# A feed-forward layer by pairs of tiles, its second product as seven block products

## The chip, the cores and the metric

The kernel runs on the 8 cores of one Trainium2 chip, each with its own eighth of the rows and no exchange between them. The metric is the device time in microseconds of the slowest core. Engines are called as in the profile: PE multiplies matrices, DVE is VectorE, ACT is ScalarE, POOL is GpSimd, SP only issues transfers.

## The reference

For x of 32 x 2048 rows of D = 1024:

```python
a = layernorm(x)
u = gamma * (a @ W_in.T + b_in)
h[t] = exp(lambda_log) * h[t-1] + u[t]
x1 = x + layernorm(h @ W_out.T + b_out + a)
q  = quant_act(x1)                       # per row: round(x * 127 / max|x|)
hh = gelu(q @ ternary(w1).T)             # H = 4096
y  = x1 + layernorm(quant_act(hh) @ ternary(w2).T)
```

Weights w1 and w2 are rounded to -1, 0, 1 times one scale each, and activations to integers up to 127 in size times a scale per row.

## The kernel before, in words

Each core has 8192 rows: NT = 64 tiles of 128 rows. Phase one, the first quarter of the span, works in 16 blocks of 512 rows: layernorm, product with W_in, scan along the rows, product with W_out, store to a scratch array (aoscr); beside it the weights are made ternary in FP8 (w1q, w2q).

Phase two, the feed-forward part, is what changes. It goes tile by tile in a written order on each engine, and semaphores are the only coupling. For a tile t:

- POOL loads x and aoscr again (`load_xa`); DVE adds them up and takes mean and variance (`residual`), POOL works out 1/sqrt (`stats2`, `stats3`), ACT applies it (`ln1_again`, `ln2`), DVE makes the residual row and its statistics (`r2_of`).
- ACT subtracts the mean (`centre`), DVE takes the largest value and the scales (`scale3`), ACT scales and rounds with a magic constant (`round3`), DVE takes the constant off again (`quant3`), SP transposes the tile by a DMA (`transpose_qd`).
- PE does layer one, `ffn1`, L542: 4 chunks of 16 matmuls into three PSUM buffers psh. ACT takes each chunk through gelu into hb, L968. DVE takes the maximum of each chunk (`max_h`, L741) and the scale (`scale4`), ACT rounds two halves (`round4`, L976), DVE takes the constant off (`quant4`, L765), SP transposes both halves (`transpose_qh`).
- PE does layer two, `ffn2`, L562: 64 matmuls into psf. DVE takes its statistics (`stats_f`), POOL works out the factors (`statsf`), ACT applies them (`ln4`, L984), DVE adds the residual row (`out`), POOL stores (`store_y`).

PE runs layer one of tile s and then layer two of tile s-2, so two tiles lie between a tile's two layers. A matmul of layer two multiplies a 128 x 128 block of activations, held in PE as weights, with 512 columns of w2q; 32 blocks of H and two halves of the columns make the 64.

## Time and profile before

| what | value |
|---|---|
| device time, three runs | 2478.06, 2478.35 (median), 2553.6 us |
| span of the profiled execution, slowest core (core 1) | 2453.2 us |
| time of the runs near it | 2478.35 us, 25.15 us above that span |
| span of the fastest core (core 2) | 2417.3 us |
| PE busy | 2344.0 us, 96% of the span |
| DVE, ACT, POOL busy | 1542.0, 1331.2 and 590.1 us (63%, 54%, 24%) |
| chain of waits: PE's share | 82%, of it psh L542 35% and psf L562 35% |

The profiled execution has no time listed of its own beside its span; the median of the runs stands for it. The span runs from the first to the last instruction of a core, and the time includes what lies around it. The chain of waits follows the work that ended last back to its releasers. An engine's busy time is its share only; what bounds a stage is read from what its instructions wait for.

### The profile page before, as it was taken

To read this page: it belongs to the slowest core of one execution; us is meant where nothing else is said; L and a number is where in the kernel's file an instruction comes from. 1 tells how busy PE (TensorE), PEld (TensorE's weight loads), DVE (VectorE), ACT (ScalarE), POOL (GpSimd) and SP (SyncE) were. 2 spreads that over 40 slices of the span, in tenths; PEclk is the share of its full clock that TensorE was granted. 3 is DMA by queue.
4 is the path that set the end of the run, shared out by engine and by line. 5 is a ranking of instruction groups with operands and counts; after the bars stand their busy time and mean duration, and the time that the engine had idled before them with its cause. 6 is when DMAs were issued, how large, how long until landed. Compare 5 with 4: busy or idle time off the path is not lost.

```text
span 2453.2 us, 34434 instructions; the slowest of 8 cores (2417.3 to 2453.2 us)
## 1 busy us (share of the span) xinstructions
PE 2344.0 (96%) x10756; PEld 1270.9 (52%) x10756; DVE 1542.0 (63%) x2325; ACT 1331.2 (54%) x1223; POOL 590.1 (24%) x1157
## 2 busy tenths in 40 slices
PE   5998999988799999999999999999999999999997
PEld 4787777767544444444444444444444444444443
DVE  4244776677676666666666666666666666666652
...
GB/s 262 253 206 226 218 265 276 188 191 206 122 139 97 99 116 106 106 95 112 112 108 95 96 118 106 108 95 112 107 113 95 96 116 107 108 95 111 92 72 43
DMA packets 401397, 330.54 MB, mean 135 GB/s; under 512 B 341440, under 2 KB 341568, under 8 KB 401216
## 3 DMA queue, kind: packets, MB, share of 16 engines
...
## 4 chain that ended last, share of the span: by engine, by line
PE 82%; DMA 7%; DVE 4%; issue 3%; ACT 3%; POOL 1%; ACTq 0%; DVEq 0%; POOLq 0%; SPq 0%
PE psh L542 35%; PE psf L562 35%; PE psu L514 7%; PE psa L495 3%; DMA xr<-x 3%; DMA wst<-w2T 3%; DMA wi_stg<-winT 1%; PE psh L562 1%; PE pst L482 1%; ACT gu L864 1%; ACT stg L870 1%; DVE yT L600 1%; DVE bn L586 1%; DVE w2q L621 0%; DVE w2q L624 0%
## 5 line engine op out<-in xcount | busy, mean ns | idle before, releaser
L542 PE MATMUL psh<-w1q,qdT 128*128 128x512 fp8e4 x4096 | 897.9, 380 | 11.0 <-ACT hb L968 5.6
L562 PE MATMUL psf<-w2q,qhT 128*128 128x512 fp8e4 x3968 | 866.5, 379 | 0.0
L968 ACT ACTIVATE hb<-psh,zerov,g 128x1024 f32<-128x1024 f32 x256 | 308.0, 1205 | 648.7 <-PE psh L542 648.7
L542 PEld LDWEIGHTS psh<-w1q,qdT 128*128 128x128 bf16 x4096 | 401.5, 98 | 497.3 <-issue 17.3
L562 PEld LDWEIGHTS psf<-w2q,qhT 128*128 128x128 bf16 x3968 | 387.9, 98 | 468.5
L741 DVE TENSOR_REDUCE mxh<-hb 128x1 f32<-128x1024 f32 x256 | 310.3, 1213 | 124.5 <-ACT hb L968 124.4
L514 PE MATMUL psu<-lnT,winTr 128*128 128x512 f32 x1024 | 258.5, 414 | 34.9 <-ACT gu L864 30.8
L976 ACT ACTIVATE y<-hb,magic,a 128x2048 f16<-128x2048 f32 x128 | 261.1, 2087 | 45.2 <-DVE a L753 43.1
L495 PE MATMUL psa<-woutTr,yT 128*128 128x512 f32 x1024 | 263.5, 413 | 0.0
L514 PEld LDWEIGHTS psu<-lnT,winTr 128*128 128x128 f32 x1024 | 206.3, 203 | 84.2 <-issue 40.3
L773 DVE BATCH_NORM_STATS2 bnf<-psf 128x6 f32<-128x512 f32 x62 | 43.4, 699 | 324.9 <-PE psf L562 324.8
L495 PEld LDWEIGHTS psa<-woutTr,yT 128*128 128x128 f32 x1024 | 199.6, 200 | 39.6
L600 DVE TENSOR_TENSOR_SCAN yT<-lamx,yT,gu 128x512 fp32r<-128x512 f32 x96 | 120.2, 1277 | 83.6 <-ACT gu L864 82.6
L864 ACT ACTIVATE gu<-psu,gbv,vecst 128x512 f32<-128x512 f32 x128 | 99.4, 777 | 129.8 <-PE psu L514 82.3
L765 DVE TENSOR_SCALAR qh<-y 128x2048 bf16<-128x2048 f16 x128 | 88.9, 695 | 49.1 <-ACT y L976 49.1
L953 ACT ACTIVATE cb<-r,nm 128x1024 f32<-128x1024 f32 x64 | 73.4, 1148 | 84.5 <-POOL nm L343 84.5
L482 PE MATMUL pst<-identt,xr 128*128 128x128 f32 x512 | 74.8, 294 | 45.8 <-DMA identt<-ident 18.6
L334 POOL TENSOR_SCALAR ve<-mv 128x1 f32<-128x1 f32 x64 | 36.6, 572 | 326.2 <-DVE mv L712 326.2
L877 ACT ACTIVATE ao<-psa,zerov 128x1024 f32<-128x1024 f32 x64 | 71.3, 1115 | 70.2 <-PE psa L495 70.2
L316 POOL TENSOR_SCALAR ve<-mv 128x1 f32<-128x1 f32 x64 | 16.3, 254 | 382.6 <-DVE mv L697 382.6
L351 POOL TENSOR_TENSOR gsq<-g 128x1 f32<-128x1 f32 x64 | 12.3, 193 | 398.0 <-DVE mvf L778 398.0
L280 POOL TENSOR_SCALAR ve<-mv 128x1 f32<-128x1 f32 x64 | 47.6, 744 | 249.0 <-DVE mv L592 248.5
...
## 6 DMA issues: line engine op xcount, KB each, us to landing
...
xr<-x POOLq DMA_DIRECT2D x60, 512.0 KB, 11.0
...
```

What stands on the lines that cost most here:

```text
L482: mm = t.transpose(pst[hf][:, 128 * r:128 * (r + 1)], xr[ta % 4][:, 128 * k:128 * (k + 1)], ident[:])
L495: mm = t.matmul(psa[ta % 2][:, 512 * hf:512 * (hf + 1)], yT3[:, k, 128 * tt:128 * (tt + 1)], woutT3[:, k, 512 * hf:512 * (hf + 1)], start= ...
L514: mm = t.matmul(psu[c % 2][:], winT4[:, k, j, :], lnT3[:, j, :], start=(j == 0), stop=(j == DT - 1))
L542: mm = t.matmul(psh[q % 3][:, 512 * hf:512 * (hf + 1)], qdT3[ta % 2][:, j, :], w1q3[:, j, 1024 * c + 512 * hf:1024 * c + 512 * (hf + 1)], ...
L562: mm = t.matmul(pf[:, 512 * hf:512 * (hf + 1)], qhT3[ta % 2][:, i, :], w2q3[:, i, 512 * hf:512 * (hf + 1)], start=(i == 0), stop=(i == HT ...
L600: v.tensor_tensor_scan(yT3[:, k, :], lamx[:, k:k + 1].to_broadcast([128, TA]), gu[c % 2][:], init, op0=ALU.mult, op1=ALU.add).then_inc(s_y)
L741: v.tensor_reduce(mxh[:, c:c + 1], hb[:, 1024 * c:1024 * (c + 1)], axis=AX.X, op=ALU.max, apply_absolute_value=True).then_inc(s_mh)
L765: v.tensor_scalar(qh[:, sl], y16[:, sl], -MAGIC, None, op0=ALU.add).then_inc(s_qh)
L864: a.activation(gu[c % 2][:], psu[c % 2][:], AF.Identity, bias=gbv[:, k:k + 1], scale=vecs[:, DT + k:DT + k + 1]).then_inc(s_gu)
L953: a.activation(cb[:], r2[t % 6][:], AF.Identity, bias=nm3[:, i:i + 1], scale=1.0).then_inc(s_c)
L968: a.activation(hb[:, 1024 * c:1024 * (c + 1)], psh[q % 3][:], AF.Gelu, bias=zerov[:], scale=g3[:, t % 4:t % 4 + 1]).then_inc(s_gel)
L976: a.activation(y16[:, sl], hb[:, sl], AF.Identity, bias=magic[:], scale=a4[:, t % 2:t % 2 + 1]).then_inc(s_y16)
```

## The change

Phase two goes by pairs of tiles. Pair 0 has the plain product (128 matmuls), the 31 others a product of 2 x 2 blocks in seven products of 16 matmuls in place of eight. With a11, a12 (first tile, first and second half of H) and a21, a22 (second tile), and the four quarters b11 to b22 of w2q, the activations give the sums s1 = a21 + a22, s2 = s1 - a11, s3 = a11 - a21, s4 = a12 - s2 (DVE, fp16, 2048 columns each) and the weights t1 = b12 - b11, t2 = b22 - t1, t3 = b22 - b12, t4 = b21 - t2 (DVE, FP8, once, in the first three slots; tw1, tw2, tw4 and, in place, b12). The products go into four PSUM banks P1, P3 (psA) and P2, P5 (psB); two copies by ACT (`copy1`, `copy5`) and two additions by DVE (`p3_add`, `c22_add`) combine them.

A slot s of PE is layer one of tile 2s, and then the seven products of pair s-1 with the four chunks of layer one of tile 2s+1 between them. psh has two buffers in place of three. Quantised activations stay in one fp16 buffer q16 (before: two bf16 buffers qd beside it) and in hb itself. The layernorm work of a tile loses both ACT passes: DVE multiplies and adds in one instruction on the raw rows, and the addition of b_out goes to POOL (`add_bo`). Factors of two tiles are worked out together by POOL in eight instructions in place of five per tile.

```diff
+            def transpose_q3(t):
                 s.wait_ge(s_qd, t + 1)
                 if t >= 2:
                     s.wait_ge(s_h, 4 * (t - 1))
-                s.dma_start_transpose(qdT3[t % 2], qd[t % 2][:]
-                                      ).then_inc(qdT_ld[t % 2], 16)
...
+                s.dma_start_transpose(qdT3[t % 2], q16[:]).then_inc(qdT_ld[t % 2], 16)
...
+            def transpose_a11(p):
+                s.wait_ge(s_qh, 4 * p + 1)
+                if p >= 1:
+                    w2_done(p - 1, 1)
+                    sums_done(p - 1)
+                s.dma_start_transpose(a11_3, y16(0, 0)).then_inc(a11_ld, 16)
...
+            for p in range(NP):
+                transpose_a11(p)
+                if p + 1 < NP:
+                    transpose_q3(2 * p + 2)
+                    transpose_q3(2 * p + 3)
+                transpose_a12(p)
+                transpose_a21(p)
+                transpose_a22(p)
...
-            def ffn1(ta):
-                t.wait_ge(qdT_ld[ta % 2], 16 * (ta // 2 + 1))
+            def w1_chunk(ta, c):
+                if c == 0:
+                    t.wait_ge(qdT_ld[ta % 2], 16 * (ta // 2 + 1))
+                q = 4 * ta + c
+                if q >= 2:
+                    t.wait_ge(s_gel, q - 1)
+                mm = None
...
+                for k in range(KH):
+                    mm = t.matmul(bank, act[:, k, :], wt[:, k, :],
+                                  start=(first and k == 0), stop=(k == KH - 1),
+                                  skip_group_check=True)
...
+            def w2(p):
+                nxt = 2 * (p + 1) + 1
+                t.wait_ge(a11_ld, 16 * (p + 1))
+                t.wait_ge(s_t4, 2 * p - 1)
+                product(P1, a11_3, b11, True).then_inc(s_w2)
+                if p + 1 < NP:
+                    w1_chunk(nxt, 0)
+                t.wait_ge(s_ssum, 4 * (p - 1) + 2)
+                if p == 1:
+                    t.wait_ge(s_tw, 1)
+                t.wait_ge(s_t4, 2 * p)
+                product(P5, a21_3, tw1_3, True).then_inc(s_w2)
+                if p + 1 < NP:
+                    w1_chunk(nxt, 1)
+                t.wait_ge(s_ssum, 4 * (p - 1) + 3)
+                if p == 1:
+                    t.wait_ge(s_tw, 2)
+                t.wait_ge(s_cp1, p)
+                product(P2, s2_3, tw2_3, False).then_inc(s_w2)
+                if p + 1 < NP:
+                    w1_chunk(nxt, 2)
+                t.wait_ge(a12_ld, 16 * (p + 1))
+                product(P1, a12_3, b21, False).then_inc(s_w2)
+                if p + 1 < NP:
+                    w1_chunk(nxt, 3)
+                if p == 1:
+                    t.wait_ge(s_tw, 4)
+                t.wait_ge(s_p3, p)
+                product(P2, s3_3, b12, False).then_inc(s_w2)
+                t.wait_ge(s_ssum, 4 * p)
+                product(P3, s4_3, b22, False).then_inc(s_w2)
+                t.wait_ge(s_c22, p)
+                product(P2, a22_3, tw4_3, False).then_inc(s_w2)
...
-            for s in range(NT + 2):
-                if s < NT:
-                    ffn1(s)
+            for s in range(NP + 1):
+                if s < NP:
+                    w1(2 * s)
+                if s < 2:
+                    w1(2 * s + 1)
+                if s == 1:
+                    w2_plain()
                 if s >= 2:
-                    ffn2(s - 2)
+                    w2(s - 1)
...
+            def resid(t):
...
                 v.wait_ge(s_ab, t + 1)
-                v.wait_ge(s_l1b, t + 1)
-                v.tensor_tensor(ab[i][:], ab[i][:], lb[i][:], op=ALU.add).then_inc(s_at)
+                v.wait_ge(r_ld[j], 16 * (t // 8 + 1))
+                v.scalar_tensor_tensor(ab[i][:], R[j][:], rstd1[:, t:t + 1], ab[i][:],
+                                       op0=ALU.mult, op1=ALU.add).then_inc(s_at)
...
+                v.wait_ge(s_rs2, t + 1)
+                v.scalar_tensor_tensor(R[j][:], ab[i][:], rstd2[:, j:j + 1], R[j][:],
+                                       op0=ALU.mult, op1=ALU.add).then_inc(s_r2)
...
+                v.wait_ge(a21_ld, 16 * (p + 1))
+                v.wait_ge(s_w2, 7 * (p - 1) + 5)
+                v.tensor_tensor(s3[:], a11[:], a21[:], op=ALU.subtract).then_inc(s_ssum)
...
+            def sum_s1(p):
+                v.wait_ge(a22_ld, 16 * (p + 1))
+                v.wait_ge(s_ssum, 4 * (p - 1) + 1)
+                v.tensor_tensor(a21[:], a21[:], a22[:], op=ALU.add).then_inc(s_ssum)
...
+            def sum_s2(p):
+                v.wait_ge(s_ssum, 4 * (p - 1) + 2)
+                v.wait_ge(s_w2, 7 * (p - 1) + 3)
+                v.tensor_tensor(s2[:], a21[:], a11[:], op=ALU.subtract).then_inc(s_ssum)
...
+            def sum_s4(p):
+                v.wait_ge(s_ssum, 4 * (p - 1) + 3)
+                v.wait_ge(a12_ld, 16 * (p + 1))
+                v.wait_ge(s_w2, 7 * (p - 1) + 6)
+                v.tensor_tensor(s4[:], a12[:], s2[:], op=ALU.subtract).then_inc(s_ssum)
...
+            def p3_add(p):
+                v.wait_ge(s_w2, 7 * p + 3)
+                v.wait_ge(s_cp5, p)
+                v.wait_ge(s_t4, 2 * p - 1)
+                v.tensor_tensor(P3, P2, s5[:], op=ALU.add).then_inc(s_p3)
+
+            def c22_add(p):
+                v.wait_ge(s_w2, 7 * p + 5)
+                v.tensor_tensor(P5, P2, s5[:], op=ALU.add).then_inc(s_c22)
...
             def out(t):
                 v.wait_ge(s_t4, t + 1)
-                v.tensor_tensor(t4[t % 2][:], t4[t % 2][:], r2[t % 6][:],
-                                op=ALU.add).then_inc(s_out)
+                v.tensor_tensor(R[t % 8][:], t4[:], R[t % 8][:], op=ALU.add).then_inc(s_out)
+
+            def w2_sum(dst, x, y, c):
+                return v.tensor_tensor(dst[:, 4 * c:4 * c + 4, :], x[:, 4 * c:4 * c + 4, :],
+                                       y[:, 4 * c:4 * c + 4, :], op=ALU.subtract,
+                                       saturate=False)
+
+            def build_t1():
+                v.wait_ge(s_u, DT * NBLK)
+                v.wait_ge(s_tern, 2 * NCH)
+                for c in range(3):
+                    w2_sum(tw1_3, b12, b11, c)
...
+            for s in range(NP + 2):
+                a, na, oa = 2 * s, 2 * (s + 1), 2 * (s - 2)
+                run, prep, done = s < NP, s + 1 < NP, s >= 2
+                late = 2 <= s <= NP
+                if done:
+                    stats_f(oa + 1)
+                if prep:
+                    resid(na)
+                if run:
+                    max_h(a, 0)
+                if prep:
+                    resid(na + 1)
+                if run:
+                    max_h(a, 1)
+                if late:
+                    sum_s3(s - 1)
+                    sum_s1(s - 1)
+                if done:
+                    out(oa)
+                if run:
+                    max_h(a, 2)
+                if late:
+                    sum_s2(s - 1)
+                if prep:
+                    r2_of(na)
+                if run:
+                    max_h(a, 3)
+                    scale4(a)
+                if done:
+                    out(oa + 1)
+                if prep:
+                    r2_of(na + 1)
+                if late:
+                    sum_s4(s - 1)
+                if run:
+                    max_h(a + 1, 0)
+                if prep:
+                    max3(na)
+                if run:
+                    quant4(a, 0)
+                if prep:
+                    max3(na + 1)
                     scale3(s + 1)
...
+                if run:
+                    max_h(a + 1, 1)
+                    quant4(a, 1)
+                if late:
+                    p3_add(s - 1)
+                if prep:
+                    quant3(na)
+                if run:
+                    max_h(a + 1, 2)
+                if prep:
+                    quant3(na + 1)
+                if run:
+                    max_h(a + 1, 3)
+                    scale4(a + 1)
+                if s == 0:
+                    build_t1()
+                if s == 1:
+                    build_t2()
+                    build_t4()
+                if s == 2:
+                    build_t3()
+                if late:
+                    c22_add(s - 1)
+                if run:
+                    quant4(a + 1, 0)
+                    quant4(a + 1, 1)
+                if 1 <= s <= NP:
...
+            def round3(t):
+                a.wait_ge(s_a3, t // 2 + 1)
                 if t >= 1:
-                    a.wait_ge(s_q16, t)
-            def round3(t):
-                a.wait_ge(s_m3, 4 * t + 4)
-                if t >= 1:
-                    a.wait_ge(s_qd, t)
-                a.activation(q16[:], cb[:], AF.Identity, bias=magic[:],
-                             scale=a3[:, t % 2:t % 2 + 1]).then_inc(s_q16)
+                    a.wait_ge(qdT_ld[(t - 1) % 2], 16 * ((t - 1) // 2 + 1))
+                a.activation(q16[:], R[t % 8][:], AF.Identity, bias=magic[:],
+                             scale=a3[:, t % 4:t % 4 + 1]).then_inc(s_q16)
...
+            def copy1(p):
+                a.wait_ge(s_w2, 7 * p + 1)
+                a.wait_ge(s_t4, 2 * p)
+                a.copy(P2, P1).then_inc(s_cp1)
+
+            def copy5(p):
+                a.wait_ge(s_w2, 7 * p + 2)
+                if p >= 2:
+                    a.wait_ge(s_c22, p - 1)
...
+            def add_bo(t):
+                i = t % 2
+                if t == 0:
+                    g.wait_ge(bo_ld, 16)
+                g.wait_ge(ab_ld[i], 16 * (t // 2 + 1))
+                g.tensor_tensor(ab[i][:], ab[i][:], bo[:], op=ALU.add).then_inc(s_ab)
...
+            for s in range(NP + 2):
+                na, oa = 2 * (s + 1), 2 * (s - 2)
+                if s >= 2:
+                    statsf(s - 2)
+                if s + 1 < NP:
+                    stats2(na)
+                    stats2(na + 1)
+                if s >= 2:
+                    store_y(oa)
+                if s + 1 < NP:
+                    stats3(na)
+                if s >= 2:
+                    store_y(oa + 1)
+                if s + 1 < NP:
+                    stats3(na + 1)
+                if s + 2 < NP:
+                    load_ab(na + 2)
+                    load_ab(na + 3)
+                    load_x_again(na + 2)
+                    load_x_again(na + 3)
+                    add_bo(na + 2)
+                    add_bo(na + 3)
```

On PE in the middle of phase two, before (psh is layer one, psf layer two):

```order
L562 MATMUL psf<-w2q,qhT 128x512 x64
L542 MATMUL psh<-w1q,qdT 128x512 x64
L562 MATMUL psf<-w2q,qhT 128x512 x64
L542 MATMUL psh<-w1q,qdT 128x512 x64
L562 MATMUL psf<-w2q,qhT 128x512 x64
```

And in the changed program, one slot:

```order
L639 MATMUL psh<-w1q,qdT 128x512 x64
L652 MATMUL psA<-w2q,a 128x512 x16
L639 MATMUL psh<-w1q,qdT 128x512 x16
L652 MATMUL psB<-tw,a 128x512 x16
L639 MATMUL psh<-w1q,qdT 128x512 x16
L652 MATMUL psB<-tw,s 128x512 x16
L639 MATMUL psh<-w1q,qdT 128x512 x16
L652 MATMUL psA<-w2q,a 128x512 x16
L639 MATMUL psh<-w1q,qdT 128x512 x16
L652 MATMUL psB<-w2q,s 128x512 x16
L652 MATMUL psA<-w2q,s 128x512 x16
L652 MATMUL psB<-tw,a 128x512 x16
```

The 64 and 64 of a tile have become 64 in one piece and eleven pieces of 16 (psA and psB are the seven products, tw the prepared weights, s the sums).

ACT there, one tile before (cb is `centre`, q `round3`, lb the two layernorm passes, y `round4`, t `ln4`):

```order
L960 ACTIVATE q<-cb,magic,a 128x1024
L968 ACTIVATE hb<-psh,zerov,g 128x1024
L939 ACTIVATE lb<-xb,nb,rstd 128x1024
L968 ACTIVATE hb<-psh,zerov,g 128x1024 x2
L945 ACTIVATE lb<-ab,nb,rstd 128x1024
L976 ACTIVATE y<-hb,magic,a 128x2048 x2
L953 ACTIVATE cb<-r_1,nm 128x1024
L968 ACTIVATE hb<-psh,zerov,g 128x1024
```

And the changed ACT in the middle of a slot (L1196 is `centre`, L1227 `copy1`, L1213 gelu, L1220 `round4`, L1233 `copy5`, L1203 `round3`):

```order
L1196 ACTIVATE R<-R,nm 128x1024
L1227 COPY psB<-psA 128x512
L1196 ACTIVATE R<-R,nm 128x1024
L1213 ACTIVATE hb<-psh,zerov,g 128x1024
L1220 ACTIVATE hb<-hb,magic,a 128x2048
L1233 COPY s<-psB 128x512
L1213 ACTIVATE hb<-psh,zerov,g 128x1024
L1220 ACTIVATE hb<-hb,magic,a 128x2048
L1203 ACTIVATE q<-R,magic,a 128x1024
L1213 ACTIVATE hb<-psh,zerov,g 128x1024
L1203 ACTIVATE q<-R,magic,a 128x1024
L1213 ACTIVATE hb<-psh,zerov,g 128x1024
```

The lb rows are gone; `round3` of the next pair's second tile, the second L1203, now stands ahead of the slot's last gelu.

DVE from the last maximum of a tile on, before (cl to g is `scale4`, r `r2_of`, qh `quant4`, the last row `stats_f`):

```order
L741 TENSOR_REDUCE mxh<-hb 128x1 x2
L747 TENSOR_REDUCE cl<-mxh 128x1
L749 RECIPROCAL iv<-cl 128x1
L753 TENSOR_SCALAR a<-iv 128x1
L757 TENSOR_SCALAR g<-cl,sw 128x1
L705 TENSOR_TENSOR r_1<-lb,xb 128x1024
L707 BN_STATS bn<-r_1 128x6
L708 BN_STATS bn<-r_1 128x6
L712 BN_AGGR mv<-bn 128x2
L765 TENSOR_SCALAR qh<-y 128x2048 x2
L773 BN_STATS bnf<-psf 128x6
```

And in the changed program at the end of a slot:

```order
L888 TENSOR_REDUCE mxh<-hb 128x1
L897 TENSOR_REDUCE cl<-mxh 128x1
L900 RECIPROCAL iv<-cl 128x1
L903 TENSOR_SCALAR g<-cl,sw 128x1
L908 TENSOR_SCALAR a<-iv 128x1
L946 TENSOR_TENSOR psB<-psB,s 128x512
L913 TENSOR_SCALAR hb<-hb 128x2048 x2
L956 BN_STATS bnf<-psA 128x6
L957 BN_STATS bnf<-psA 128x6
L961 BN_AGGR mvf<-bnf 128x2
L956 BN_STATS bnf<-psB 128x6
```

The addition into psB (`c22_add`), for which PE's last product of the slot waits, stands behind `scale4` of the second tile; the statistics of both tiles follow behind the last `quant4`.

## Rows read from the trace of the kernel before

**Rows 1.** Cores: span of the slowest and its mean clock.

```profile
core 1: 2453.2 us, clock 0.973
```

**Rows 2.** Windows: stretch, length, busy us and count of PE, PEld, DVE, ACT, POOL, clock, DMA, GB/s.

```profile
709.00:2404.00 1695.00, 1695.00 (x7855) 768.40 (x7853) 1100.73 (x1763) 892.86 (x671) 368.94 (x842) 1.00 0.45 103
```

**Rows 3.** Page, groups: count, busy us, mean ns, idle before.

```profile
L542 PE MATMUL psh<-w1q,qdT 128*128 128x512 fp8e4 x4096 | 897.9, 380 | 11.0 <-ACT hb L968 5.6
L562 PE MATMUL psf<-w2q,qhT 128*128 128x512 fp8e4 x3968 | 866.5, 379 | 0.0
```

**Rows 4.** Timeline of PE: start us, busy us, what.

```profile
652.61 7.08 PE L542 MATMUL psh<-w1q,qdT 128*128 128x512 fp8e4 x32
691.99 10.52 PE L542 MATMUL psh<-w1q,qdT 128*128 128x512 fp8e4 x48 [2.63 <-DMA qdT<-qd]
708.85 13.98 PE L562 MATMUL psf<-w2q,qhT 128*128 128x512 fp8e4 x64
...
1219.94 13.98 PE L542 MATMUL psh<-w1q,qdT 128*128 128x512 fp8e4 x64
1233.76 13.98 PE L562 MATMUL psf<-w2q,qhT 128*128 128x512 fp8e4 x64
```

**Rows 5.** Timeline of DVE in the middle of phase two.

```profile
1203.32 1.23 DVE L690 TENSOR_TENSOR ab<-ab,lb 128x1024 f32<-128x1024 f32 x1 [0.17 <-DVE ab L687]
...
1206.23 1.19 DVE L741 TENSOR_REDUCE mxh<-hb 128x1 f32<-128x1024 f32 x1
1207.70 1.22 DVE L741 TENSOR_REDUCE mxh<-hb 128x1 f32<-128x1024 f32 x1 [0.28 <-ACT hb L968]
...
1209.62 0.15 DVE L753 TENSOR_SCALAR a<-iv 128x1 f32<-128x1 f32 x1 [0.17 <-DVE iv L749]
...
1212.87 0.69 DVE L765 TENSOR_SCALAR qh<-y 128x2048 bf16<-128x2048 f16 x1
...
1220.21 0.70 DVE L773 BATCH_NORM_STATS2 bnf<-psf 128x6 f32<-128x512 f32 x1 [5.33 <-PE psf L562]
...
1221.81 1.19 DVE L717 TENSOR_REDUCE mx<-cb 128x1 f32<-128x1024 f32 x1
```

**Rows 6.** Timeline of ACT there.

```profile
1209.93 4.08 ACT L976 ACTIVATE y<-hb,magic,a 128x2048 f16<-128x2048 f32 x2 [0.65 <-DVE a L753]
1215.37 1.15 ACT L953 ACTIVATE cb<-r,nm 128x1024 f32<-128x1024 f32 x1 [1.36 <-POOL nm L343]
...
1224.82 1.20 ACT L984 ACTIVATE t<-psf,B,A 128x1024 f32<-128x1024 f32 x1
1225.90 1.23 ACT L960 ACTIVATE q<-cb,magic,a 128x1024 f16<-128x1024 f32 x1
```

**Rows 7.** One line's view, the 64 transposes of `transpose_qd` (L449).

```profile
DMA to landing us min/median/max: 3.1/5.0/7.4
```

**Rows 8.** Timeline of DVE and POOL in phase one; last row of phase two.

```profile
392.09 3.64 DVE L600 TENSOR_TENSOR_SCAN yT<-lamx,yT,gu 128x512 fp32r<-128x512 f32 x3
392.29 1.10 POOL L280 TENSOR_SCALAR ve<-mv 128x1 f32<-128x1 f32 x1 [1.65 <-DVE mv L592]
393.54 1.37 POOL L284 TENSOR_TENSOR rstd<-ve,mhalf 128x1 f32<-128x1 f32 x1
...
1206.49 0.24 POOL L316 TENSOR_SCALAR ve<-mv 128x1 f32<-128x1 f32 x1 [5.47 <-DVE mv L697]
```

**Rows 9.** Timeline, the end of the span.

```profile
2435.78 0.70 DVE L773 BATCH_NORM_STATS2 bnf<-psh 128x6 f32<-128x512 f32 x1 [7.14 <-PE psh L562]
...
2437.62 0.19 POOL L351 TENSOR_TENSOR gsq<-g 128x1 f32<-128x1 f32 x1 [7.77 <-DVE mvf L778]
...
2439.52 0.26 POOL L369 TENSOR_SCALAR B<-mvf,A 128x1 f32<-128x1 f32 x1 [0.17 <-POOL A L365]
...
2441.24 1.23 DVE L782 TENSOR_TENSOR t<-t,r 128x1024 f32<-128x1024 f32 x1 [3.78 <-ACT t L984]
2443.02 0.64 POOL L385 DMA_DIRECT2D y<-t  x1 [3.24 <-DVE t L782]
```

680 lines of the change are left out of this document (362 added, 318 removed).

## The prediction, made before the run

> **What bounds the kernel now.** I read the cores first: the slowest ran 2453.2 us at a mean clock of 0.973 [rows 1]. The windows then show that in phase two PE is busy for all of 1695 us, at clock 1.00, while DVE is busy 1100.73 us (65%) and ACT 892.86 us (53%) of it [rows 2]. The groups say what fills PE: layer one and layer two, 4096 and nearly as many matmuls, with 11.0 and 0.0 us of idle time before them [rows 3]. Their mean of 380 ns is that of overlapping records; the price of one is a difference of starts, 1233.76 - 1219.94 = 13.82 us for 64, so 0.2159 us each [rows 4]. A pair of tiles takes 256 x 0.2159 = 55.3 us. Phase two begins at 652.61, with a few stalls until layer two starts at 708.85 [rows 4]; from there PE never waits. So fewer matmuls are worth their full price, as long as nothing else takes longer than PE. That condition is the whole question.
>
> **What goes.** 31 pairs lose 16 matmuls each: 496 x 0.2159 = 107 us. PE alone would then need 240 x 0.2159 = 51.8 us per slot. ACT loses four layernorm passes of a pair and gains two short copies; at 53% busy this costs nothing by itself.
>
> **What comes to DVE.** Per slot four additions of 2048 fp16 columns, two of 512 into PSUM; four additions of 1024 leave (b_out goes to POOL, two adds become one). No row has an fp16 addition of two tensors. The bounds: 0.69 us, the one-source fp16 pass of the same width, and 2.46 us, twice the f32 addition of 1024 [rows 5]. I take 1.23 us: two fp16 columns in the time of one f32 column. The Trainium skill, VectorE: DVE Perf Modes, section "The perf-mode tier table", gives 1224 ns for such an addition in SBUF; by it the sum would be the same, and no row here shows it. DVE's list then adds up to about 41 of 51.8 us. By load it fits; in its written order it need not.
>
> **The loop through one slot.** DVE, ACT and POOL wait for each other in a fixed order, so I walked one slot, from the moment the scale of the second tile is ready (`scale4`, t = 0) to the same moment a slot later. Prices are starts to next starts: a maximum 1.13, its 1.22 less the 0.09 by which records of one engine overlap, `resid` and `r2_of` 2.9 each, from 1203.32 to 1206.23; statistics 1.6, from 1220.21 to 1221.81; `quant4` 0.69 [rows 5]; two roundings 4.08, `centre` 1.15, `ln4` 1.20, `round3` 1.23 [rows 6]; a gelu as `ln4`; a handover between engines 0.1 to 0.15.
> - To 5.0: two roundings on ACT, the last `quant4`. Beside it `c22_add` at 0.8, then PE's last product, so the next slot of PE begins at 4.3.
> - To 8.1: two `stats_f`, which all stand behind `quant4`.
> - To 16.1: `resid`, maximum, `resid` on DVE would end at 15.1. But POOL's eight small instructions start at 8.4; five took 2.16 us (2437.62 to 2439.78), so eight take 3.3 [rows 9]. In phase one such an instruction took 1.10 and 1.37 us beside scans of DVE, which read two tensors of SBUF, and 0.24 us beside none [rows 8]. The two `resid` additions read two as well, so I hold POOL until each ends: factors at 13.5, `ln4` 14.9, gelu 16.0, and the second maximum waits for it.
> - To 23.4: that maximum, s3, s1 (1.4 with its wait), `out` to 21.0; then `ln4` of the second tile, which t4's single buffer puts behind `out`, and the third gelu.
> - To 35.0: maximum, s2, `r2_of`, maximum, `scale4` 1.0, `out`, `r2_of`.
> - To 38.8: POOL's negated mean of the second tile, held by s4 (1.2 us) that DVE starts in the same moment, then `centre`, then the first gelu of the second tile, which stands behind both `centre`. PE's third chunk of that tile needs its PSUM buffer, 9 pieces of 3.454 us after PE's start, so at 35.4: PE waits 3.5 us here.
> - To 46.8 on DVE: maximum, two maxima of the residual rows, two `quant4`, five small scale instructions (1.1), maximum, `p3_add`, `quant3` 0.4.
> - To 51.9: the transpose of q16, 5.0 us to landing by the median [rows 7]. It is on the path now: q16 has one buffer, `round3` of the second tile waits for the landing, and the slot's last gelu stands behind it on ACT. Before, qd had two buffers and nobody waited.
> - To 56.5: `round3`, gelu, maximum, `scale4`.
>
> So the loop needs **56.5 us**, 4.7 more than PE's own work and 1.2 more than the pair took before. The saving of PE is spent waiting, most visibly for `c22_add` behind `scale4`. On SP nothing queues ahead of the transpose on this path: a11's is issued at about 41.9, before it, and a12's waits behind it but is wanted only in the next slot. There is a second, shorter loop through PE itself: its start, the walk to the gelu at 38.8, and the six pieces that follow, 6 x 3.454 = 20.7; it gives 53.4.
>
> **One-off parts.** Layer one begins at about 654 (two prepared tiles in place of one) and slot 0 ends near 690, against 691.99 for the same point before [rows 4], since PE stalled there too. In slot 1 DVE starts late behind `build_t1`: 4 x 2048 FP8 columns, priced as f32 at 2.3 us each, 9 us; the gelu that PE's seventh chunk needs comes 33.6 us into the slot in place of 20.7, so the slot takes 55.3 + 12.9 = 68 us and ends at 758. t2 and t4, 18 us more, lie beside the plain products. In slot 2 `build_t3` stands ahead of `c22_add` and PE's fifth product waits for it: 9.1 + 3.5 + 0.6 = 13.2 us over a slot. FP8 additions could cost half (two columns at a time), which would give back about 10 us, or nothing less. The last pair has nothing to hide behind: 32 us for seven products with the waits between them, then 10.6 us of statistics, factors, two `ln4` and two `out`, and as before 10.7 us from the end of the last `out` to the end of the span (2453.2 less 2442.5) [rows 1, 9]: 53 us.
> Sum: 758 + 13.2 + 30 L + 53.1 = 824.5 + 30 L. With L = 56.5 the span is 2519.5 us, 66 above 2453.2. The profiled execution has no other time; the median of the runs shown stands 25.15 us above its span, which I add: **2545 us**, 2.7% above 2478.35. Break-even is L = 54.3; 2% either way (about what a measurement of this kernel can tell from no change) means L below 52.6 or above 55.9.
>
> **Rivals.**
> - *The waits fit beside PE; faster.* The transpose lands in its shortest time, 3.1 [rows 7], and POOL is not held at the two places (1.0 and 1.1 us): L = 52.5, and below it PE's 51.8 decides. 824.5 + 30 x 52.5 + 25.15 = 2425, by PE alone 2404. For it: q16's transpose may stand alone on the DMA engines; against: the loads of the next pair, 2 MB, go out just before it. It decides if the loop is below 52.6.
> - *Half of it; no change.* The transpose at 3.1 and the held POOL: L = 54.7, 2491 us.
> - *POOL's wide addition holds DVE; slower still.* `add_bo` reads two tensors for 1024 columns, twice a slot, while DVE does `quant4`, the scales and `quant3` on the loop. Priced at DVE's own 1.23 us [rows 5], +2.4: L = 58.9, 2617 us. The rows show only POOL held by DVE, never the reverse, since no wide POOL instruction is there [rows 8]. The Trainium skill, SBUF - State Buffer, section "Who interferes with whom", says that of a DVE instruction with two SBUF inputs and a GpSimd one that reads SBUF whichever is second waits for the whole of the first; by that rule, this rival is the case, and it speaks against the change.
> - *fp16 additions at the f32 rate.* 4 x 1.23 more on the loop: L = 61.4, 2692 us.
> - That the change doesn't do what it says: the order of PE shows the eleven pieces of 16, so this has no share.
>
> **Numbers.** Forecast 0.38 (its own range 2505 to 2580, 0.06 of it within 2%), faster rival 0.23, half of it 0.19, `add_bo` 0.15, fp16 rate 0.05. Faster by over 2%: 0.23. Within 2%: 0.19 + 0.06 = 0.25. Slower: 0.32 + 0.15 + 0.05 = 0.52. Cases of both signs hold most of the chance, so the range goes from PE's own bound, 2405, to the `add_bo` case, 2620; what it leaves out is the last rival and the tails, with the landing and fp16 bounds inside it.
>
> **What would show each step.** PE's time from one 64-piece of layer one to the next is the slot: 51.8 if only PE bounds it, 56.5 by the loop, nearly 59 with `add_bo`. PE should wait before the third chunk of the second tile (for a gelu) and before the last product (for `c22_add`, L946); ACT at `round3` (L1203) for a DMA; DVE's fp16 additions should take 1.2 us, and POOL's factors about 5 us. POOL's `add_bo` and DVE's `quant4` beside it, longer than 0.69 us, show the port. I would be wrong above all if the transpose landed much sooner than 5 us beside the loads, or if the two walks of ACT and DVE slipped past each other differently by 3 us in 56: then PE's 51.8 decides and the change gains 3%.

## The result and the profile after

The changed kernel took **2610.40 us** (median of 4 runs, 2601.87 to 2765.79), the kernel before 2478.20 us in the same session: a ratio of 1.0517, 95% interval 1.0464 to 1.0571. It is slower by 5%. The forecast was 2545 us, slower by 2.7%; the sign and the loop of waits were as forecast, several sizes were not, and 65 us were missing. Medians take in every execution, and ratios leave out those in which the cores of one die ran at a visibly lower clock.

| | before | after |
|---|---|---|
| median | 2478.20 us | 2610.40 us |
| profiled execution, its slowest core | 2453.2 us (core 1) | 2600.3 us (core 6), its time 2601.87 us |
| first matmul of layer one on that core | 652.61 us | 695.46 us |
| PE busy | 2344.0 us, 96% | 2323.1 us, 89% |
| DVE busy | 1542.0 us | 1754.2 us |
| steady slot (a pair of tiles) on PE | 55.3 us | 56.85 us |

Cores of the changed kernel, span and mean granted clock:

```profile
core 1: 2553.5 us, clock 0.960
...
core 6: 2600.3 us, clock 0.933
```

Where [rows 1] had 0.973, core 6 has 0.933. Next the windows of core 6 (columns as in rows 2), two blocks of phase one and the stretch of rows 2:

```profile
279.00:317.80 38.80, 37.99 (x161) 31.81 (x160) 25.61 (x30) 24.44 (x32) 11.62 (x17) 0.81 0.80 243
394.60:429.20 34.60, 33.05 (x161) 27.15 (x160) 25.10 (x30) 25.37 (x34) 13.52 (x16) 1.00 0.82 247
709.00:2404.00 1695.00, 1539.01 (x6924) 674.91 (x6923) 1243.85 (x1720) 728.49 (x577) 495.95 (x805) 0.97 0.41 99
```

In the stretch where PE had been busy for all of 1695 us [rows 2] it is busy for 1539.01; DVE went from 1100.73 to 1243.85, still 73%. No engine is full now, as in a loop of waits. The first two windows are the same work (161 matmuls) at clock 0.81 and at 1.00: 38.8 against 34.6 us.

The page's groups that answer to [rows 3], and two that wait (count, busy and mean ns, idle before):

```profile
L639 PE MATMUL psh<-w1q,qdT 128*128 128x512 fp8e4 x4096 | 921.9, 382 | 82.7 <-ACT hb L1213 71.5
L1203 ACT ACTIVATE q<-R,magic,a 128x1024 f16<-128x1024 f32 x64 | 79.4, 1240 | 226.4 <-DMA qdT<-q 133.2
L652 PE MATMUL psB<-tw,a 128*128 128x512 fp8e4 x992 | 242.4, 401 | 58.1 <-DVE psB L946 58.1
L433 POOL TENSOR_TENSOR ab<-ab,bo 128x1024 f32<-128x1024 f32 x64 | 151.2, 2379 | 74.2 <-DMA ab<-aoscr 59.3
```

Layer one waited 11.0 us before and waits 82.7 now, mostly for a gelu; the last product waits 58.1 us for `c22_add` (L946); `round3` on ACT waits 133.2 us for the landing of a transpose. The slot on PE:

```profile
1517.82 3.61 PE L652 MATMUL psB<-tw,a 128*128 128x512 fp8e4 x16 [1.75 <-DVE psB L946]
1521.27 10.52 PE L639 MATMUL psh<-w1q,qdT 128*128 128x512 fp8e4 x48
1532.39 3.61 PE L639 MATMUL psh<-w1q,qdT 128*128 128x512 fp8e4 x16 [0.60 <-ACT hb L1213]
1535.84 3.62 PE L652 MATMUL psA<-w2q,a 128*128 128x512 fp8e4 x16
1539.83 3.61 PE L639 MATMUL psh<-w1q,qdT 128*128 128x512 fp8e4 x16 [0.38 <-ACT hb L1213]
...
1554.98 3.61 PE L639 MATMUL psh<-w1q,qdT 128*128 128x512 fp8e4 x16 [1.17 <-ACT hb L1213]
...
1565.85 3.61 PE L652 MATMUL psB<-w2q,s 128*128 128x512 fp8e4 x16 [0.35 <-DVE psA L942]
1569.30 3.62 PE L652 MATMUL psA<-w2q,s 128*128 128x512 fp8e4 x16
1574.67 3.61 PE L652 MATMUL psB<-tw,a 128*128 128x512 fp8e4 x16 [1.75 <-DVE psB L946]
1578.12 4.05 PE L639 MATMUL psh<-w1q,qdT 128*128 128x512 fp8e4 x18
```

From 1521.27 to 1578.12 are 56.85 us for 240 matmuls, which need 51.8. Five waits of 0.35 to 1.75 us, none of them large, add up to 4.25 us; with some 0.16 us more at each restart (an estimate from the starts) they make up the difference of 5.05. On DVE and POOL in the same slot:

```profile
1557.86 1.21 DVE L856 TENSOR_REDUCE mx<-R 128x1 f32<-128x1024 f32 x1
1559.25 1.17 DVE L863 TENSOR_TENSOR cr<-mx,rstd 128x2 f32<-128x2 f32 x1 [0.17 <-DVE mx L856]
1560.52 2.20 DVE L866 TENSOR_SCALAR cl<-cr 128x2 f32<-128x2 f32 x1
1562.83 0.17 DVE L868 RECIPROCAL iv<-cl 128x2 f32<-128x2 f32 x1
```
```profile
1551.33 1.17 POOL L360 TENSOR_SCALAR nm<-mv 128x1 f32<-128x1 f32 x1 [1.85 <-DVE mv L852]
...
1558.04 4.66 POOL L433 TENSOR_TENSOR ab<-ab,bo 128x1024 f32<-128x1024 f32 x2 [1.99 <-DMA ab<-aoscr]
```

`cr` and `cl` work on two columns; `cr` reads two tensors, `cl` one. `cr` ends at 1560.42, where the first of the two additions of POOL ends (1558.04 + 2.35), and `cl` at 1562.72, where the second ends (1562.70). The maximum of 1024 columns that began at 1557.86 was not held. The factors of the scale come 3.0 us late, on the loop. This is the rival on `add_bo`. It goes the other way too: POOL's negated mean (L360), asked for beside the fp16 subtraction of `sum_s4`, takes 1.17 us in place of 0.24. The Trainium skill, SBUF - State Buffer, section "Who interferes with whom", says that a DVE instruction with two inputs in SBUF contends with a GpSimd one that reads SBUF, and that of DVE's instructions with one input `tensor_scalar` can contend too. The trace agrees: `cr` is of the first kind, `cl` of the second, and each ends with one of POOL's additions.

Finally the transpose of q16 (its line, then ACT):

```profile
DMA to landing us min/median/max: 3.0/3.2/8.2
```
```profile
1563.48 1.24 ACT L1203 ACTIVATE q<-R,magic,a 128x1024 f16<-128x1024 f32 x1 [3.11 <-DVE a L876]
1564.63 1.19 ACT L1213 ACTIVATE hb<-psh,zerov,g 128x1024 f32<-128x1024 f32 x1
1569.29 1.24 ACT L1203 ACTIVATE q<-R,magic,a 128x1024 f16<-128x1024 f32 x1 [3.47 <-DMA qdT<-q]
```

The median landing fell from 5.0 [rows 7] to 3.2 us; it was issued at 1566.16 and `round3` went on at 1569.29. It is on the loop all the same.

**Where the time went**, slowest core against slowest core of the two profiled executions, 147.1 us: the last block of phase one begins 29.1 us later (640.3 against 611.2); from there to layer one 13.8 us more (55.2 against 41.4); phase two 104.3 us more (1904.8 against 1800.6). In phase two, slot 1 costs 16.6 over 55.3, slot 2 27.6, the 29 slots after it 1.69 each or 49.1 together, the last pair and the end 11.4 (58.3 against 46.9). Slot 0 gives 0.4 back.

### The profile page after: what moved, and what is told of

It reads as the page before. It is cut to its first block, busy times and chain, and to the rows that moved or that the text cites. A ratio compares the mean times of both kernels' runs of the same rounds, so it can differ in the third digit from the quotient of the medians.

```text
span 2600.3 us, 33624 instructions; the slowest of 8 cores (2549.7 to 2600.3 us)
## 1 busy us (share of the span) xinstructions
PE 2323.1 (89%) x10260; PEld 1255.9 (48%) x10260; DVE 1754.2 (67%) x2367; ACT 1203.0 (46%) x1157; POOL 739.9 (28%) x1158
## 4 chain that ended last, share of the span: by engine, by line
DVE 35%; PE 21%; issue 19%; ACT 11%; DMA 8%; POOL 2%; DVEq 1%; ACTq 1%; SPq 0%; POOLq 0%
PE psu L613 8%; PE psa L594 6%; ACT hb L1220 4%; ACT hb L1213 4%; DMA qdT<-q 4%; DVE mxh L888 3%; DVE R L846 3%; DVE ab L832 3%; DVE cl L866 2%; PE psh L639 2%; DMA wst<-w2T 2%; DVE mx L856 2%; DVE bn L849 2%; PE psB L652 2%; DVE R L965 2%
## 5 line engine op out<-in xcount | busy, mean ns | idle before, releaser
L639 PE MATMUL psh<-w1q,qdT 128*128 128x512 fp8e4 x4096 | 921.9, 382 | 82.7 <-ACT hb L1213 71.5
L639 PEld LDWEIGHTS psh<-w1q,qdT 128*128 128x128 f16 x4096 | 398.1, 98 | 589.1 <-issue 127.4
L1213 ACT ACTIVATE hb<-psh,zerov,g 128x1024 f32<-128x1024 f32 x256 | 302.9, 1196 | 174.6 <-PE psh L639 174.5
L1220 ACT ACTIVATE hb<-hb,magic,a 128x2048 f16<-128x2048 f32 x128 | 267.4, 2089 | 78.9 <-DVE a L908 75.6
L652 PE MATMUL psB<-tw,a 128*128 128x512 fp8e4 x992 | 242.4, 401 | 58.1 <-DVE psB L946 58.1
L652 PE MATMUL psA<-w2q,a 128*128 128x512 fp8e4 x1056 | 241.2, 382 | 8.5 <-ACT t L1240 8.5
L1196 ACT ACTIVATE R<-R,nm 128x1024 f32<-128x1024 f32 x64 | 73.5, 1148 | 321.7 <-POOL nm L360 321.7
L652 PEld LDWEIGHTS psB<-tw,a 128*128 128x128 f16 x992 | 99.6, 102 | 195.2 <-issue 95.4
L1203 ACT ACTIVATE q<-R,magic,a 128x1024 f16<-128x1024 f32 x64 | 79.4, 1240 | 226.4 <-DMA qdT<-q 133.2
L433 POOL TENSOR_TENSOR ab<-ab,bo 128x1024 f32<-128x1024 f32 x64 | 151.2, 2379 | 74.2 <-DMA ab<-aoscr 59.3
L652 PEld LDWEIGHTS psA<-w2q,a 128*128 128x128 f16 x1056 | 103.8, 98 | 135.6 <-issue 12.8
L913 DVE TENSOR_SCALAR hb<-hb 128x2048 f16<-128x2048 f16 x128 | 87.8, 688 | 91.9 <-ACT hb L1220 91.9
L652 PE MATMUL psB<-w2q,s 128*128 128x512 fp8e4 x496 | 113.4, 382 | 24.6 <-DVE w2q L968 16.6
```

Of the source, the lines that this page charges most:

```text
L433: g.tensor_tensor(ab[i][:], ab[i][:], bo[:], op=ALU.add).then_inc(s_ab)
L639: mm = t.matmul(psh[q % 2][:, 512 * hf:512 * (hf + 1)], qdT3[ta % 2][:, j, :], w1q3[:, j, 1024 * c + 512 * hf:1024 * c + 512 * (hf + 1)], ...
L652: mm = t.matmul(bank, act[:, k, :], wt[:, k, :], start=(first and k == 0), stop=(k == KH - 1), skip_group_check=True)
L913: v.tensor_scalar(y16(t, hf), y16(t, hf), -MAGIC, None, op0=ALU.add).then_inc(s_qh)
L1203: a.activation(q16[:], R[t % 8][:], AF.Identity, bias=magic[:], scale=a3[:, t % 4:t % 4 + 1]).then_inc(s_q16)
L1213: a.activation(hb[t % 2][:, 1024 * c:1024 * (c + 1)], psh[q % 2][:], AF.Gelu, bias=zerov[:], scale=g3[:, t % 4:t % 4 + 1]).then_inc(s_gel)
```

## The experiments

"Slot" below is the median over the eight cores of the mean of the 28 slots from slot 3 to slot 30 (slot 31, which prepares no further pair, takes 52 us on core 6); for the changed kernel it is 57.15 us, in which a few slots longer than the 56.85 above are contained. "The stretch before layer one" goes from PE's start of the last block of phase one to its first matmul of layer one, as the mean of the cores.

**The kernel before, once more** (no edit).

> The kernel before once more, for the part that both kernels share. In the first trace its 16 blocks of phase one took 34.4 us each at the full clock and 38.8 us in the first blocks of core 1, which ran at about 0.82; in the changed kernel every core had 3 to 8 such slow blocks, and layer one began 2 to 56 us later than before. Theory A, the granted clock of phase one varies from run to run whatever the kernel: layer one begins anywhere from 617 to 680 us on the 8 cores here too, and the span moves with it. Rival, the changed kernel itself brings the low clock: here layer one begins at 617 to 653 us again and the span of the slowest core is within 5 us of 2453.

2451.57 us, slowest core 2450.0. Layer one began at 618 to 650 us over the cores, in the first trace at 617 to 653. That is what the rival said, not the theory; how far it goes is taken up below, under layer one's start. The stretch before layer one took 38.6 us (39.4 in the first trace, 52.5 in the changed kernel).

**No addition of b_out** (left out of the computation).

```diff
-g.tensor_tensor(ab[i][:], ab[i][:], bo[:], op=ALU.add).then_inc(s_ab)
+g.tensor_scalar(ve2[:, i:i + 1], zerov[:], 0.0, None, op0=ALU.add).then_inc(s_ab)
```

> The changed kernel without the addition of b_out on GpSimd (it is left out; a one-column instruction keeps the semaphore). A slot of PE now takes 56.85 us. Theory A, GpSimd's two wide additions hold two small instructions of VectorE, 1.2 and 2.2 us in place of 0.2, on the loop: without them the slot takes 53.9 us, 30 slots give 88 us back. Rival, the two are long for another reason (their form, two columns wide): they stay long, the slot stays 56.9.

2497.24 us (a second execution took 2622.12); slot **54.38 us**, 2.8 less than 57.15. DVE on core 0:

```profile
1522.35 0.17 DVE L864 TENSOR_TENSOR cr<-mx,rstd 128x2 f32<-128x2 f32 x1 [0.17 <-DVE mx L857]
1522.62 0.17 DVE L867 TENSOR_SCALAR cl<-cr 128x2 f32<-128x2 f32 x1
```

Both at 0.17 us again. Over all cores and these slots the two had medians of 0.94 and 2.20 us in the changed kernel, 2.8 us over this: the slot lost the whole of it. The stretch before layer one became 48.8 us in place of 52.5.

**Two q16 buffers** (the room comes from s5, which is laid into s2).

```diff
-q16 = sb("q16", [128, D], F16)
+q16 = [sb(f"q16_{i}", [128, D], F16) for i in range(2)]
...
-                if t >= 1:
-                    a.wait_ge(qdT_ld[(t - 1) % 2], 16 * ((t - 1) // 2 + 1))
...
+                if t >= 2:
+                    a.wait_ge(qdT_ld[t % 2], 16 * (t // 2))
...
             def copy5(p):
-                a.wait_ge(s_w2, 7 * p + 2)
+                a.wait_ge(s_w2, 7 * p + 3)
+                a.wait_ge(s_ssum, 4 * p)
```

> The changed kernel with two buffers q16, so that round3 of the second tile no longer waits for the first tile's transpose; s5 lies in s2's memory to make room, and its copy waits for the third product. Theory A, that wait of 3.46 us on ScalarE is on the loop: the slot falls from 56.85 to 53.4 us. Rival, another wait ends at nearly the same time (PE's own loop through the first gelu of the second tile): the slot stays above 55.5. The port theory says that the two small scale instructions stay at 1.2 and 2.2 us here.

2457.68 us; slot **53.38 us**, 3.8 less. PE on core 7 keeps two waits:

```profile
1524.82 3.61 PE L639 MATMUL psh<-w1q,qdT 128*128 128x512 fp8e4 x16 [1.01 <-ACT hb L1215]
...
1535.78 3.61 PE L652 MATMUL psB<-w2q,s 128*128 128x512 fp8e4 x16 [0.43 <-DVE psA L944]
```

The wait for `c22_add` is gone. (The edit also makes `copy5` wait longer, for the third product and for s4, since s5 now lies in s2; so the gain is net of that.) Slot 2 fell as well, from between 82 and 85 us to 68.3: the scale of the last tile no longer stands behind a landing, so `build_t2` and `build_t4` start earlier (more on that below). The hold of `cl` (2.21 us on core 6) is still there.

**`c22_add` ahead of the last maximum and `scale4`.**

```diff
+                if late and s != 2:
+                    c22_add(s - 1)
                 if run:
                     max_h(a + 1, 3)
...
-                if late:
+                if late and s == 2:
                     c22_add(s - 1)
```

> The changed kernel with c22_add ahead of the last maximum of the second tile (not in slot 2). PE waits 1.75 us before each last product for this addition, the largest single wait of PE in a slot. Theory A, the loop runs through VectorE and ScalarE and not through PE: the wait goes, PE waits as much longer elsewhere, and the slot stays 56.85 us within 0.3. Rival, what PE waits for is what bounds: the slot falls by 1.75 to 55.1 us.

2560.62 us; slot **57.1 us**, as before the edit. PE on core 6, the last product of one slot and the chunk that now waits:

```profile
1530.64 3.62 PE L652 MATMUL psB<-tw,a 128*128 128x512 fp8e4 x16
...
1547.12 5.30 PE L639 MATMUL psh<-w1q,qdT 128*128 128x512 fp8e4 x16 [2.51 <-ACT hb L1215]
```

The largest wait on PE's list (58.1 us) was removed and nothing was gained: PE's next slot starts earlier and waits for the gelu instead. The wait marked where the loop met PE; it was not in the loop. (The total is lower than the changed kernel's because phase one went faster in this run: layer one began at 653 us at the latest.)

**The same additions, later**, when DVE has the second tile's factor.

```diff
                     load_x_again(na + 3)
+                    g.wait_ge(s_a4, na)
                     add_bo(na + 2)
```

> Edit: the additions of b_out stay, on the same engine and of the same size, but POOL waits with them until DVE has the factor of the second tile (semaphore s_a4), past the small operations of scale3. Theory (DVE's small operations are held while POOL's additions run): cr and cl take 0.16 to 0.17 us again, the slot falls from 56.85 us to about 54.4 us, as it did without the additions (54.4 on seven cores of eight); the additions now lie beside the last product's operations of DVE, and what they hold there (the roundings of the last pieces) has 10 us until PE wants it. Rival (the additions cost through the data they write or through POOL's time, wherever they stand): slot 56 to 57. Rival (they hold whatever stands beside them, the adder before the last product too): c22_add and the roundings take 2 to 4 us more and the slot is 57 or over.

2555.56 us; slot **55.23 us**, 1.9 less, where leaving the additions out gave 2.8. DVE and then POOL on core 6:

```profile
1533.64 0.16 DVE L864 TENSOR_TENSOR cr<-mx,rstd 128x2 f32<-128x2 f32 x1 [0.17 <-DVE mx L857]
1533.91 0.17 DVE L867 TENSOR_SCALAR cl<-cr 128x2 f32<-128x2 f32 x1
...
1547.57 0.82 DVE L914 TENSOR_SCALAR hb<-hb 128x2048 f16<-128x2048 f16 x1 [1.64 <-ACT hb L1221]
1549.76 1.40 DVE L914 TENSOR_SCALAR hb<-hb 128x2048 f16<-128x2048 f16 x1 [1.36 <-ACT hb L1221]
```
```profile
1545.49 5.12 POOL L433 TENSOR_TENSOR ab<-ab,bo 128x1024 f32<-128x1024 f32 x2 [15.03 <-DVE a L909]
```

The same work with the same data at another moment gives back two thirds, so these two thirds are the overlap and not the work or its transfers. I had priced the new place at nothing. But the second `quant4` takes 1.40 instead of 0.69 us there, and two `stats_f`, `resid` and `ln4` stand behind it, which would be 0.7 of the 0.9 us that are missing. Slots 1 and 2 became longer, 75 to 76.5 and 88 to 91 us over the cores (71 to 72 and 82 to 84 before the edit); why stays open.

**Two q16 and no addition** (b_out left out of the computation).

> Edit: both edits at once, a second q16 with s5 laid into s2, and no addition of b_out (left out of the computation). PE's own work in a slot is 240 groups of 128x512 at 0.2158 us = 51.8 us. Theory (one chain through DVE and ACT per slot, both terms stand in it one after the other until PE is the bound): 56.9 - 3.5 - 2.5 = 50.9, under PE's work, so the slot is 51.8 us and the waits for gelu that stay, about 52.5. Rival (the two are alternatives on parallel paths, the longer counts): no better than the second q16 alone, 53.4.

2424.63 us; slot **52.54 us**. PE keeps one wait on core 6:

```profile
1549.72 3.61 PE L640 MATMUL psh<-w1q,qdT 128*128 128x512 fp8e4 x16 [0.47 <-ACT hb L1216]
```

The two edits add up until PE is the bound (57.15 - 3.8 - 2.8 = 50.6, below 51.8). So it is one chain, with both terms in a row.

**Five edits**: two q16, the additions later, the first `max3` ahead of `sum_s4`, the FP8 sums spread over pauses of DVE in slots 0 to 2, and `resid` and `centre` behind more of phase one.

```diff
...
+PIECES = {(0, 0): (0,), (0, 1): (1,), (0, 2): (2,), (0, 3): (3,),
+          (1, 0): (4, 5), (1, 1): (6,), (1, 2): (7, 8, 9), (1, 3): (10, 11),
+          (2, 0): (12,), (2, 1): (13,), (2, 2): (14, 15)}
...
+                gap(s, 0)
...
+                gap(s, 1)
...
+                gap(s, 2)
...
+                gap(s, 3)
...
```

> Edits: second q16, additions of b_out after the factor of the second tile, max3 of the first tile ahead of sum_s4 (so that POOL's negated mean is not held), the FP8 sums of weight quadrants spread over DVE's pauses of slots 0 to 2, and the two first resid and centre behind more scans and behind the last gamma_u of phase one. By my theory: slot 52.5; slot 2 loses most of PE's 14 us wait for the weight sum (68 to about 57); the stretch between the last block of phase one and layer one 5 to 10 us shorter than 52; layer one starts near 640, 107 + 57 + 28 x 52.5 + 86 + 25 = 1745, in all 2385 to 2420, faster than the kernel before (ratio 0.965 to 0.98). Rival (the hold moves with the additions and the second q16 already had all there is): slot 53.4 to 54.5, 2420 to 2460, no difference that counts.

The median was 2422.56 us, and the kernel before had 2456.29 beside it. The two lowest executions took 2403.61 (the profiled one) and 2405.54 us, the lowest of the kernel before 2454.31, so some 2% less. Slot **52.10 us**, slot 2 55.2 to 56.9 us (from 82 to 85), slots 0 and 1 together 110 us as in the changed kernel, the stretch before layer one 47.8 us. The whole computation is done here.

**The changed kernel once more** (no edit).

> The changed kernel itself once more. Theory (the late start of layer one, 695 us on the slowest core against 653 of the kernel before, is 11 us of the change's own prelude and the rest the granted clock of phase one, which varies from run to run): the slot is 56.9 again, the starts of layer one lie at 640 to 675 as in the other runs of variants with the same phase one, and the time is 2550 to 2610. Rival (the change itself makes phase one slow): starts at 650 to 695 again.

2605.46 us beside 2456.29; profiled execution 2587.15, slot 57.26, layer one from 647.6 to 676.1 us, between what the theory and the rival said.

**Six edits**: the five, and b_out's buffer laid where its transfer can start two chunks earlier.

```diff
...
-            s.wait_ge(s_tern, 2 * NCH)
+            s.wait_ge(s_tern, 2 * NCH - 2)
             s.dma_start(bo[:], bout_d).then_inc(bo_ld, 16)
...
```

> Edits: the five edits of the run before and a sixth, b_out is laid over the staging buffer that is free two chunks earlier, so its transfer is issued two chunks of the scan of W2 sooner (some 5 us of the 12.5 us that POOL waited for it before slot 0). Theory (one late transfer holds DVE's first resid and, behind it, the last scans): the stretch from the last block of phase one to layer one is 43 to 45 us instead of 48, the slot stays 52.1 us, and the time is 2395 to 2405, faster than the kernel before by 2% to 2.5% if its own time is 2455. Rival (the scans of phase one bound that stretch whenever b_out comes): 47 to 48 us again, and a time not told from the run before.

2435.39 us median against 2473.16; ratio **0.9858**, interval 0.9784 to 0.9932: below the kernel before by 1.4%, which is clear of no difference, but not of 2%. The expected 2395 to 2405 us was missed; the lowest execution took 2409.77. Slot 52.2. The stretch before layer one took 47.1 us, against 47.8: the rival holds. The transfer of b_out was issued 6.6 us sooner, counted from the start of the last block in the mean of the cores, but landed only 3.0 us sooner (8.7 against 11.7 us), so this tests an earlier landing less than was meant, and the stretch is 0.7 us shorter with it.

**The first `max3` ahead of `sum_s4`, alone.**

```diff
+                if prep:
+                    max3(na)
                 if late:
                     sum_s4(s - 1)
                 if run:
                     max_h(a + 1, 0)
-                if prep:
-                    max3(na)
```

> Edit alone: DVE takes the maximum of the next pair's first tile (max3) ahead of sum_s4, so that POOL's negated mean of the second tile starts beside a reduce and not beside the FP16 subtraction. Theory (that instruction of POOL takes 0.24 us instead of 1.17 us and stands on the chain mean, centre, second max3, scale3): the slot is 55.9 us. Rival (DVE's order, not that mean, sets when scale3 starts, because two other things of DVE stand ahead of it): 56.9 us still. Rival (sum_s4, now later, holds PE): 57.5 us or more.

2578.37 us; slot **56.44 us**, 0.7 less where 0.9 was to be had. POOL, then DVE, on core 6:

```profile
1550.68 0.24 POOL L360 TENSOR_SCALAR nm<-mv 128x1 f32<-128x1 f32 x1 [1.85 <-DVE mv L852]
```
```profile
1557.34 1.70 DVE L863 TENSOR_TENSOR cr<-mx,rstd 128x2 f32<-128x2 f32 x1 [0.17 <-DVE mx L856]
1559.15 2.22 DVE L866 TENSOR_SCALAR cl<-cr 128x2 f32<-128x2 f32 x1
```

The mean is not held any more, as expected. But `cr` now meets POOL's addition earlier in its course and takes 1.70 instead of 1.17 us: part of the gain went into the other hold.

**Two q16 alone, timed.**

> The second q16 alone (s5 laid into s2), timed now. Theory (slot 53.4 and slot 2 of 68 us, against 54.7 us of the kernel before in its loop, and a start of layer one 13 us later): 2440 to 2465, within 2% of the kernel before. Rival (its single low time was a mild phase one): 2480 or more.

2493.30 us against 2473.16. The rival holds, and for its reason: the loop is what it was (slot 53.5, slot 2 68.3), but core 6 started layer one at 690.3 us, where the latest core of the earlier trace did at 674.4. So the 2457.68 us above came of a mild phase one. The spans of cores 0 to 5 were 2413.2 to 2443.5 us, near those of the kernel before, that of core 6 2492.3. With this one edit the loop is shorter than that of the kernel before, but the time is not: all four executions took 2489.12 us or more.

## Why the prediction was right and where it was off

- **PE's saving is spent in a loop of waits: right; the length of the loop: right in part by luck.** It said 56.5 us per slot and 56.85 us were measured. The steps, from `scale4` of the second tile (1517.02), show that the sum is better than its terms. Until the first gelu of the second tile: 37.8 against 38.8 forecast. Until the first `quant3` ends: 49.0 against 46.8. Until `round3` goes on: 52.3 against 51.9. Until the next scale: 56.85 against 56.5. Three errors of 1 to 3 us cancelled.
- **The second maximum waits for the gelu: wrong.** I held POOL's factors until 13.5 by two `resid` additions. They took 4.2 us, until 12.8, and only their first instruction was held (POOL, after the statistics of the pair):

```profile
1525.56 1.16 POOL L384 TENSOR_TENSOR gsq<-g 128x2 f32<-128x2 f32 x1 [19.71 <-DVE mvf L961]
...
1529.55 0.24 POOL L408 TENSOR_SCALAR B<-nBf 128x2 f32<-128x2 f32 x1 [0.16 <-POOL nBf L404]
```

  The next seven fitted between two `resid` additions. The gelu ended at 15.2 and the maximum followed `resid` on DVE at 15.5, where 16.1 was forecast; by the first gelu of the second tile the walk was 1.0 us ahead. PE waited 1.17 us before the third chunk of the second tile where 3.5 were forecast. The rest of that difference are two waits of PE ahead of it (0.60 and 0.38), which the walk did not have.
- **`add_bo` at no cost: the step that failed.** It was a rival with 0.15, priced at 2.4 us a slot; it is the case and costs 2.8 (slot without it 54.38). The forecast's sum had it at nothing, and the rival's price went by DVE's own time, 1.23 us, where POOL needs 2.38 for the same addition. [Rows 8] showed POOL held by DVE, and I took the lack of a wide POOL instruction in the trace as a reason for a low chance. The rule of the Trainium skill that was named beside that rival is borne out by `cr` at 1.17 and `cl` at 2.20 us. The sign that I had named did not come: in the slot shown both `quant4` near the additions took 0.68 us (1557.26 and 1564.41), as neither ran beside them.
- **The transpose at 5.0 us on the loop: right in place, 1.8 us too long.** It landed in 3.1 to 3.2; why sooner than before, no run shows. Its edit alone gives 3.8 us. With a landing of 5.0 the slot would have been near 59: the rival on `add_bo`, as worked out, had this 5.0 in it.
- **The shorter loop through PE, 53.4: not shown.** From the numbers beside it, 38.8 less PE's start at 4.3, plus 20.7, comes 55.2. It changed nothing, as both are below 56.5, and with two q16 the slot was 53.38, so this loop is no longer than that.
- **`nm` held by `sum_s4` for 1.2 us: right** (1.17), with 0.7 us of it to be had by itself.
- **fp16 additions at 1.23 us: right** (1.21 to 1.23). The Trainium skill, VectorE: DVE Perf Modes, section "The perf-mode tier table", has 1224 ns for it: the trace agrees.
- **FP8 additions at 2.3 us each: right.** Eight took 17.90:

```profile
796.77 17.90 DVE L968 TENSOR_TENSOR tw<-w2q,tw 128x2048 fp8e4<-128x2048 fp8e4 x8
```

- **Slot 2 at L + 13.2: too small, 13.2 us.** Forecast 69.7, measured 82.9. I wrote that t2 and t4 lie beside the plain products. On core 6 they ended at 814.67, 8 us into slot 2. The scale ahead of them stood behind `round3`, and that behind a transpose of q16 which SP had not issued. PE, SP and ACT in slot 1:

```profile
778.72 7.07 PE L652 MATMUL psA<-w2q,a 128*128 128x512 fp8e4 x32
```
```profile
785.87 1.67 SPq L533 DMA_TRANSPOSE a<-hb  x1
787.69 7.69 SPq L519 DMA_TRANSPOSE qdT<-q  x2
```
```profile
792.24 1.24 ACT L1203 ACTIVATE q<-R,magic,a 128x1024 f16<-128x1024 f32 x1 [12.41 <-DMA qdT<-q]
```

  q16 was ready at 779.44, when `quant3` (0.42 us from 779.02) ended. But a11's transpose (L533) stands ahead of it in SP's queue, and a11 came free only when PE's first plain products ended at 785.79. So 8.25 of the 12.41 us are the queue. "On SP nothing queues ahead of the transpose" holds in the steady slot and not in slot 1: this is the sentence of the working that failed here. PE then waited twice in slot 2, and once more at the end of the kernel:

```profile
826.84 6.41 PE L639 MATMUL psh<-w1q,qdT 128*128 128x512 fp8e4 x16 [9.97 <-ACT hb L1213]
...
877.44 5.02 PE L652 MATMUL psB<-w2q,s 128*128 128x512 fp8e4 x16 [16.57 <-DVE w2q L968]
...
2550.42 6.48 PE L652 MATMUL psA<-w2q,a 128*128 128x512 fp8e4 x16 [8.46 <-ACT t L1240]
```

  With two q16 slot 2 is L + 14.9, near the L + 13.2 of the forecast; with the sums spread, L + 3 to L + 5.
- **The last pair at 53.1: 5.2 too small** (58.3). The 8.46 us of PE's wait for `ln4` of the pair before is in it.
- **Layer one at about 654: too early by 41 us on the profiled core.** I allowed 1.4 us for preparing a second tile; it is 13.5 in the mean of the cores, in two traces (52.5 against 39.4 and 38.6). Without the addition it is 48.8, so 3.7 us of it are POOL's two additions: DVE's first `resid` waits for one and is then held by the other, with the last scans of phase one behind it. Their wait for b_out's transfer is not in these 3.7, since the run without the additions has the same wait. What the other 9.8 us are stays open. POOL, then DVE, on core 6:

```profile
654.28 4.73 POOL L433 TENSOR_TENSOR ab<-ab,bo 128x1024 f32<-128x1024 f32 x2 [14.84 <-DMA bo<-b_out]
```
```profile
656.84 3.26 DVE L832 SCALAR_TENSOR_TENSOR ab<-R,rstd,ab 128x1024 f32<-128x1024 f32 x1 [4.18 <-POOL ab L433]
```

  The other 28 us are phase one itself, above. Eleven traces have the changed kernel's blocks of phase one. In them the last block of the latest core starts at 601.5 to 640.3 us, with the same instructions; in the two traces of the kernel before at 611.2 and 611.7. Means over the cores are 591 to 618, and 592.5 and 597.6. More can be had from the spans: in the two traces of the kernel before, the mean span of the cores is 1840.0 and 1839.7 us more than the mean start of the last block. With it, as an estimate, the eleven executions of the kernel before at 2440.36 to 2472.54 us have mean starts of 589 to 613. The two kernels overlap, so most of these 28 us are the draw of one run, not the change. Whether the changed kernels draw later blocks on average (603.7 against that estimate's 598.6) stays open.
- **From span to time: 25.15 us added; the step was wrong.** In every execution on record that lists both, the time is 1.5 to 1.7 us above the slowest core's span (2601.87 against 2600.3). So 25.15 us do not lie around the span: the profiled execution of the kernel before was a faster one than its timed ones, and its own time was about 2455 us (an estimate). Of the 10.1 us between 2610.40 and 2600.3, 8.5 are again the difference between the median and the profiled execution.

In one line, on the profiled core: 41.5 (layer one's start) + 3.0 (slot 0) + 3.9 (slot 1) + 13.2 (slot 2) + 14.3 (29 slots) + 5.2 (end) - 15.1 (10.1 in place of 25.15) = 66 us, to rounding the 65.4 between 2545 and 2610.40. The loop's slots have 14.3 of it; the rest lies outside the loop, on which most of the working was spent. That 2610.40 lies inside the stated range is owed in part to the 25.15 us: with 1.5 in their place the forecast would have been 2521.
